# One pool of five PSUM banks in place of three fixed sets, and another way of rounding the ternary weights

## The diff under test

All PSUM uses but S and PV (psS, psO) draw from one pool of five banks. A loop over all ticks, run when the kernel is built, gives each use the bank that a table of holding times (`HOLD`) says comes free first, and `wait_for_bank` waits for the reader of the use that had this bank before. A use by the weights' sum is in the pool too. Each kind of use has its own semaphore for its release. The butterflies 6 to 11 of the feed-forward are spread (0.32 ticks apart and not 0.12), and other positions move by up to 2.2 ticks.

The weights' steps get positions of their own, from -8 to 46, with the first three loads at -40. A piece was rounded by two VectorE instructions (`is_lt` into a scratch tile, `is_gt` less that); it is now scaled and shifted by ScalarE in float32, clipped by VectorE, both in place, and shifted back and converted to fp8 by ScalarE.

```diff
-        psA = pb("psA", [128, 2, 512], F32)
+        POOLED = 5
+        ps = pb("ps", [128, POOLED, 512], F32)
         psS = pb("psS", [128, 2, 512], F32)
         psO = pb("psO", [128, 512], F32)
-        psX = pb("psX", [128, 512], F32)
-        psC = pb("psC", [128, 2, 512], F32)
 
 
...
-            PLACE += [(8 * j - 9.6, "a_row", j), (8 * j - 7.4, "a_maxrow", j)]
-        PLACE += [(-46, "a_load", 0), (-40, "a_stat", 0), (-39.5, "a_rstd", 0), (-38.7, "a_norm", 0),
-                  (-35.6, "a_chi", 0), (-33.8, "a_clo", 0), (-33, "a_xhi", 0), (-32.6, "a_xlo", 0)]
-        for p, pos in enumerate((20.4, 22.5, 29.5, 36.4)):
+            PLACE += [(8 * j - 9.2, "a_row", j), (8 * j - 7.6, "a_maxrow", j)]
+        PLACE += [(-46, "a_load", 0), (-40, "a_stat", 0), (-39.0, "a_rstd", 0), (-39.3, "a_norm", 0),
+                  (-35.4, "a_chi", 0), (-33.8, "a_clo", 0), (-33, "a_xhi", 0), (-30.4, "a_xlo", 0)]
+        for p, pos in enumerate((21.8, 22.6, 30.4, 37.1)):
...
-            PLACE.append(((53.8 + 0.45 * i if i < 6 else 59.2 + 0.12 * (i - 6) if i < 12 else 62.2 + 2.0 * (i - 12)), "c_fly", i))
-        for pos, name, q in ((62.8, "c_hT", 0), (64.0, "c_hT", 1), (65.1, "c_hT", 2), (65.3, "c_had2", 0), (66.0, "c_hT", 3),
-                             (67.0, "c_had2", 1), (67.5, "c_had2", 2), (69.1, "c_had2", 3)):
+            PLACE.append(((53.8 + 0.45 * i if i < 6 else 59.2 + 0.32 * (i - 6) if i < 12 else 62.2 + 2.0 * (i - 12)), "c_fly", i))
+        for pos, name, q in ((62.8, "c_hT", 0), (64.0, "c_hT", 1), (64.9, "c_hT", 2), (65.5, "c_had2", 0), (66.1, "c_hT", 3),
+                             (67.2, "c_had2", 1), (67.7, "c_had2", 2), (69.3, "c_had2", 3)):
             PLACE.append((pos, name, q))
-        PLACE.append((71.2, "c_hq", 0))
+        PLACE.append((70.9, "c_hq", 0))
         for q in range(FS):
-            PLACE += [(72.2 + 0.5 * q, "c_hqT", q), (74.1 + 0.55 * q, "c_down", q)]
-
-        LAG_ACT = {"a_proj": 0.6, "b_s": 0.65, "b_p": 0.9, "b_oT": 1.1, "c_zT": 0.8, "c_had": 1.6, "c_gate": 0.7, "c_hT": 0.7, "c_had2": 0.75}
-        LAG_DVE = {"a_proj": 1.0, "a_max": 0.55, "a_row": 0.3, "b_out": 0.7, "c_had": 0.6, "c_xqT": 0.45, "c_gate": 1.1, "c_up": 0.6, "c_had2": 1.3,
-                   "c_hqT": 0.4, "c_down": 1.9}
+            PLACE += [(72.3 + 0.5 * q, "c_hqT", q), (74.1 + 0.75 * q, "c_down", q)]
+
...
+        PLACE += [(-40.1, "w_load", 0), (-39.8, "w_load", 1), (-40.2, "w_load", 2)]
+        for m in range(3):
+            w_at, i = -8.0 + 17.0 * m, 5 * m
+            for k in range(4):
+                PLACE.append((w_at + 1.3 * k, "w_abs", i + k))
+            PLACE += [(w_at + 1.5, "w_load", i + 3), (w_at + 7.2, "w_sum", m), (w_at + 7.2, "w_scale", m)]
+            for k in range(1, 5):
+                PLACE += [(w_at + 7.0 + 2.0 * k, "w_round", i + k), (w_at + 8.3 + 2.1 * k, "w_cast", i + k)]
+                if i + k + 3 < 15:
+                    PLACE.append((w_at + 9.0 + 2.0 * k, "w_load", i + k + 3))
+        PLACE.append((46.0, "w_ready", 0))
+
+        LAG_ACT = {"w_round": -0.8, "a_proj": 0.6, "b_s": 0.65, "b_p": 0.9, "b_oT": 1.1, "c_zT": 0.8, "c_had": 1.6, "c_gate": 0.7, "c_hT": 0.7, "c_had2": 0.75}
+        LAG_DVE = {"w_sum": -0.5, "w_round": -0.0, "a_proj": 1.0, "a_max": 0.55, "a_row": 0.3, "b_out": 0.7, "c_had": 0.6, "c_xqT": 0.45, "c_gate": 1.1, "c_up": 0.6, "c_had2": 1.3,
+                   "c_hqT": 0.3, "c_down": 1.9}
         LAG_POOL = {"b_p": 2.5}
...
-        def c_bank_of(par, u):
-            return psC[:, (u + par * C_USES) % 2, :]
-
-        def c_free_count(u):
-
-            if u == C_USES - 1:
-                return y_done, 1, 1
-            mine = C_ORDER[u][0] in SCALAR_FREES
-            count = sum((name in SCALAR_FREES) == mine for name, _ in C_ORDER[:u + 1])
-            return (c_free_a, C_FREES_A, count) if mine else (c_free_v, C_FREES_V, count)
...
+        def released(name, i):
+
+            return {"a_proj": (proj_taken, J_USES, PROJ.index(i) + 1 if name == "a_proj" else 0),
+                    "a_max": (max_taken, M_USES, i + 1 if name == "a_max" else 0),
+                    "a_row": (row_taken, NP, i + 1 if name == "a_row" else 0),
+                    "b_oT": (ot_copied, NP, i + 1 if name == "b_oT" else 0),
+                    "b_out": (y1_done, 1, 1), "c_zT": (zt_copied, 1, 1), "c_had": (xq_done, 1, 1), "c_xqT": (xqt_done, 1, 1),
+                    "c_gate": (gate_done, FS, i + 1 if name == "c_gate" else 0),
+                    "c_up": (up_done, FS, i + 1 if name == "c_up" else 0),
+                    "c_hT": (ht_copied, FS, i + 1 if name == "c_hT" else 0),
+                    "c_had2": (had2_copied, FS, i + 1 if name == "c_had2" else 0),
+                    "c_hqT": (hqt_taken, FS, i + 1 if name == "c_hqT" else 0), "c_down": (y_done, 1, 1), "w_sum": (w_scaled, 3, i + 1 if name == "w_sum" else 0)}[name]
+
+        HOLD = {"w_sum": 2.0, "a_proj": 2.2, "a_max": 1.0, "a_row": 0.8, "b_oT": 1.0, "b_out": 3.0, "c_zT": 1.0, "c_had": 2.0, "c_xqT": 1.0,
+                "c_gate": 1.8, "c_up": 1.4, "c_hT": 1.1, "c_had2": 1.3, "c_hqT": 1.0, "c_down": 3.5}
+        STARTS = sorted([(pos % TICKS, int(pos // TICKS), name, i) for pos, name, i in PLACE
+                         if name in HOLD and not (name in ("b_out", "c_down") and i)], key=lambda e: round(e[0], 3))
+        BANK, USED_LAST = {}, {}
+        free_at, user = [0.0] * POOLED, [None] * POOLED
+        for t in range(-2, B + 3):
+            for pos, period, name, i in STARTS:
+                n = t - period
+                if 0 <= n < B and (n == 0 or name != "w_sum"):
+                    bank = free_at.index(min(free_at))
+                    BANK[name, i, n], USED_LAST[name, i, n] = bank, user[bank]
+                    user[bank] = (name, i, n)
+                    free_at[bank] = max(free_at[bank], TICKS * t + pos) + HOLD[name]
+
+        def bank_of(name, i, n):
+            return ps[:, BANK[name, i, n], :]
...
-        W_STEPS = [("w_load", 0), ("w_load", 1), ("w_load", 2)]
-        for m in range(3):
-            i = 5 * m
-            W_STEPS += [("w_abs", i), ("w_load", i + 3), ("w_abs", i + 1), ("w_abs", i + 2), ("w_abs", i + 3),
-                        ("w_scale", m)]
-            for j in range(1, 5):
-                W_STEPS += [("w_round", i + j)] + ([("w_load", i + j + 3)] if i + j + 3 < len(LOADS) else [])
-        W_STEPS.append(("w_ready", 0))
...
-            def weights(a, b):
-                for name, i in W_STEPS[a * len(W_STEPS) // (2 * TICKS):b * len(W_STEPS) // (2 * TICKS)]:
-                    if name in steps_of:
-                        steps_of[name](i)
-
-            def iteration(t, parity, check):
-                tick = 0
+            def iteration(t, parity):
                 for pos, offset, name, i in plan:
-                    if check and t in (-1, 0) and pos >= tick + 1:
-                        weights((t + 1) * TICKS + tick, (t + 1) * TICKS + int(pos))
-                        tick = int(pos)
-                    if not check or 0 <= t + offset < B:
+                    if 0 <= t + offset < B and (t + offset == 0 or not name.startswith("w_")):
                         steps_of[name](t + offset, (parity + offset) % 2, i)
-                if check and t in (-1, 0):
-                    weights((t + 1) * TICKS + tick, (t + 2) * TICKS)
 
             for t in range(-2, B + 2):
-                iteration(t, t % 2, True)
+                iteration(t, t % 2)
...
-            def w_scale(m):
+            def w_total(n, par, m):
 
                 dve.wait_ge(abs_done, 4 * (m + 1))
                 V.tensor_reduce(ws[:, 12:13], w_abs_sum[:], AX.X, ALU.add).then_inc(w_rowsum, 1)
+
+            def w_scale(n, par, m):
+
                 dve.wait_ge(w_sum, m + 1)
-                link(V.tensor_scalar(ws[:, m:m + 1], psC[:, 0, 0:1], 1.0 / (N * FF), Q_EPS, ALU.mult, ALU.max))
-                link(V.tensor_scalar(ws[:, 4 + m:5 + m], ws[:, m:m + 1], 0.5, None, ALU.mult))
-                link(V.tensor_scalar(ws[:, 8 + m:9 + m], ws[:, m:m + 1], -0.5, None, ALU.mult))
-
-            def w_round(i):
-                m, piece = LOADS[i]
-                t = piece_of(TERNARY[m][1], m, piece).rearrange("p a f -> p (a f)")
-                dve.wait_ge(raw_in[i % 3], 16 * (i // 3 + 1))
-                link(V.tensor_scalar(w_below, raw[i % 3], ws[:, 8 + m:9 + m], None, ALU.is_lt))
-                V.scalar_tensor_tensor(t, raw[i % 3], ws[:, 4 + m:5 + m], w_below, ALU.is_gt,
-                                       ALU.subtract, saturate=False).then_inc(raw_rounded, 1)
-                dve.wait_ge(raw_rounded, 4 * m + i % 5)
-
-            def w_finish(_):
-
+                link(V.tensor_scalar(ws[:, m:m + 1], bank_of("w_sum", m, 0)[:, 0:1], 1.0 / (N * FF), Q_EPS, ALU.mult, ALU.max))
+                V.reciprocal(ws[:, 8 + m:9 + m], ws[:, m:m + 1]).then_inc(w_scaled, 1)
+
+            def w_round(n, par, i):
+                m = LOADS[i][0]
```

(177 more changed lines are left out.)

73 lines of the change are left out of this document (32 added, 41 removed).

## What the kernel has to compute

```python
def reference(x, ctx_2048, g_xattn, g_ffn, L0_xattn_Wq, L0_xattn_Wkv, L0_xattn_Wout, L0_xattn_bout,
              L0_ffn_w_gate, L0_ffn_w_up, L0_ffn_w_down):
    # x, ctx_2048: (32, 128, 512) float32; Wq (512,128), Wkv (1024,128), Wout (128,512); w_gate, w_up (2048,512), w_down (512,2048)
    x = x + jnp.tanh(g_xattn[0]) * _L0_xattn_ref(_layernorm(x, axis=-1), ctx_2048, Wq, Wkv, Wout, bout)
    x = x + jnp.tanh(g_ffn[0]) * _L0_ffn_ref(_layernorm(x, axis=-1), w_gate, w_up, w_down)
    return x
...
    # _L0_xattn_ref, 8 heads of 64
        q = jnp.einsum('oc,bcn->bon', Wq, x)
        kv = jnp.einsum('oc,bcm->bom', Wkv, context)
        ...
        sim = jnp.einsum('bhdi,bhdj->bhij', q, k)
        attn = jax.nn.softmax(sim, axis=-1)
        out = jnp.einsum('bhij,bhdj->bhid', attn, v)
        out = jnp.transpose(out, (0, 1, 3, 2)).reshape(b, HIDDEN, -1)
        return jnp.einsum('oc,bcn->bon', Wout, out) + bout[None, :, None]
...
    # _L0_ffn_ref
        def act_quant(x):
            scale = 127.0 / jnp.clip(jnp.max(jnp.abs(x), axis=-1, keepdims=True), EPS)
            q = jnp.clip(jnp.round(x * scale), -128.0, 127.0) / scale
        ...
        def weight_quant(w):
            scale = jnp.clip(jnp.mean(jnp.abs(w)), EPS)
            q = jnp.clip(jnp.round(w / scale), -1.0, 1.0) * scale
        ...
        def h_bitlinear(x, w):
            xq = act_quant(fwht(x))          # fwht: normalized Walsh-Hadamard transform of the last axis
            wq = weight_quant(w)
            return jnp.einsum('bsh,oh->bso', xq, wq)
        gate = h_bitlinear(hidden_states, w_gate)
        up = h_bitlinear(hidden_states, w_up)
        return h_bitlinear(jax.nn.silu(gate) * up, w_down)
```

## Baseline

| what | value |
|---|---|
| time, median of 3 runs | 2544.77 us (2543.12 to 2546.93) |
| the profiled execution, its time and its span | 2544.98 us, 2543.1 us |
| TensorE (PE) busy | 2247.9 us, 88% |
| VectorE (DVE) busy | 2026.0 us, 80% |
| ScalarE (ACT) busy | 1695.2 us, 67% |
| GpSimd (POOL) busy | 1487.6 us, 58% |
| mean granted clock of TensorE | 0.942 |

### Profiler output for the unedited kernel

One profiled execution on the slowest core, in us unless ns is written; L12 is line 12 of the kernel. 1 busy time (PEld: TensorE's weight loads), 2 busy tenths in 40 slices (PEclk: granted clock), 3 DMA queues, 4 the chain that ended last, 5 costly groups with the idle time before them and its releaser, 6 DMA issues.

```text
span 2543.1 us, 57948 instructions
## 1 busy us (share of the span) xinstructions
PE 2247.9 (88%) x21510; PEld 1335.5 (53%) x21510; DVE 2026.0 (80%) x3822; ACT 1695.2 (67%) x2589; POOL 1487.6 (58%) x1382
## 2 busy tenths in 40 slices
PE   3668999999999989999999999998999999899986
PEld 0335555555555655555555555565555555555553
DVE  6778888788888778888878888877888887888865
ACT  2657767766766766776776676676677677667661
POOL 0566656665666566565666566656656566656560
PEclk7779999999999999999999999999999999999998
DMA  6421212112122221221211212222122121121200
GB/s 204 145 55 50 60 52 63 51 46 57 51 57 58 55 52 47 57 58 51 64 51 47 55 51 58 57 55 52 50 55 56 51 64 51 47 55 51 52 9 9
DMA packets 144646, 146.81 MB, mean 58 GB/s; under 512 B 28912, under 2 KB 127984, under 8 KB 143088
## 3 DMA queue, kind: packets, MB, share of 16 engines
q1 hardware_dynamic: 144368, 143.11, 20.9%
HBM read 33.69 MB, written 8.39 MB: 17 GB/s over the span
## 4 chain that ended last, share of the span: by engine, by line
PE 59%; DVE 17%; issue 11%; POOL 10%; ACT 2%; DMA 0%; SPq 0%; DVEq 0%; POOLq 0%; ACTq 0%
POOL P_hl L466 7%; PE psA L846 7%; DVE neg_max L552 5%; PE psS L867 5%; PE psC L941 5%; PE psS L866 5%; PE psC L969 5%; PE psC L992 5%; PE psX L903 4%; PE psO L882 4%; PE psO L884 3%; PE psO L883 3%; PE psA L791 3%; DVE hb L647 3%; PE psA L792 2%
## 5 line engine op out<-in xcount | busy, mean ns | idle before, releaser
L466 POOL TENSOR_TENSOR P_hl<-P,P_hl 128x512 f16<-128x512 f32 x1024 | 1227.0, 1222 | 594.8 <-ACT P_hl L746 594.0
L552 DVE TENSOR_REDUCE neg_max<-psA 128x1 f16<-128x512 f32 x1024 | 696.8, 687 | 312.4 <-PE psA L846 311.0
L739 ACT ACTIVATE P<-psS 128x512 f32<-128x512 f32 x1024 | 612.3, 598 | 400.1 <-PE psS L867 365.8
L746 ACT CAST P_hl<-P 128x1024 f16<-128x1024 f32 x512 | 536.1, 1047 | 31.4 <-ACT P L739 0.4
L846 PE MATMUL psA<-k,q 128*128 128x512 f16 x1024 | 409.3, 400 | 162.3 <-DVE neg_max L552 85.2
L882 PE MATMUL psO<-v_hi,P_hl 128*128 128x65 f16 x4096 | 442.7, 197 | 39.5 <-DVE O L574 25.7
L882 PEld LDWEIGHTS psO<-v_hi,P_hl 128*128 128x128 f16 x4096 | 387.2, 100 | 126.2 <-DVE O L574 85.7
L884 PE MATMUL psO<-v_hi,P_hl 128*128 128x65 f16 x4096 | 442.3, 197 | 0.0
L883 PE MATMUL psO<-v_lo,P_hl 128*128 128x64 f16 x4096 | 441.9, 196 | 0.0
L867 PE MATMUL psS<-q,k 65*128 65x512 f16 x1024 | 407.4, 398 | 0.0
L883 PEld LDWEIGHTS psO<-v_lo,P_hl 128*128 128x128 f16 x4096 | 385.6, 100 | 41.0 <-issue 1.9
(11 more groups left out here) (126 smaller groups left out, 3449.8 us busy)
## 6 DMA issues: line engine op xcount, KB each, us to landing
q<-qk SPq DMA_DIRECT2D x768, 64.0 KB, 2.0
k<-qk SPq DMA_DIRECT2D x768, 64.0 KB, 2.0
xt<-in_x SPq DMA_DIRECT2D x32, 256.0 KB, 2.8
ct<-in_ctx SPq DMA_DIRECT2D x32, 256.0 KB, 2.9
out_y<-yo SPq DMA_DIRECT2D x32, 256.0 KB, 2.0
hb<-in_w_gateT SPq DMA_DIRECT2D x4, 1024.0 KB, 6.9
hb<-in_w_upT SPq DMA_DIRECT2D x3, 1024.0 KB, 5.1
hb<-in_w_downT SPq DMA_DIRECT2D x3, 1024.0 KB, 5.5
```

The source lines that it names most:

```text
L466: G.tensor_tensor(P_hl[:, h % 2, 1, 2 * pr + k, :], P[:, c % 2, k * N:k * N + N], P_hl[:, h % 2, 0, 2 * pr + k, :], ALU.subtract).then_inc ...
L552: V.tensor_reduce(neg_max[:, i // NT, i % NT:i % NT + 1], a_bank("a_max", i), AX.X, ALU.max, negate=True).then_inc(max_taken, 1)
L739: S.activation(P[:, c % 2, (jt % 2) * N:(jt % 2 + 1) * N], psS[:, u % 2, :], ACT.Exp).then_inc(p_done, 1)
L746: S.copy(P_hl[:, h % 2, 0, 2 * pr:2 * pr + 2, :], P[:, c % 2, :].rearrange("p (t i) -> p t i", t=2)).then_inc(p_hi, 1)
```

## Measured

Change in run time: -2.5%.

The changed kernel takes 2482.1 us (median of 4 runs, 2481.13 to 2483.08) against 2545.85 us of the kernel before on the same chip: ratio 0.9753, 95% interval 0.9737 to 0.9768. The prediction of 2430 us (2385 to 2500) had the sign and the range right and nearly twice the gain: 63.8 us measured (2545.85 - 2482.1), 115 us forecast (2545 - 2430).

The account below looks back on a forecast made before the run. TensorE was taken to set the steady batch (busy 67.6 of about 74 us), stopping while psA banks wait for VectorE. 2545 - 110 (31 batches) - 8 (start) = 2427, stated as 2430 us; range 2385 to 2500 us.

Parts of the forecast that it names:

- 3.6 of the 4.8 us a batch: Steady batches: of TensorE's 4.8 us wait for the psA banks, 3.6 us would go, about 110 us over 31 batches.
- the start: First batch: stage B stays near 92 us, bound by ScalarE at about 89 us; the ticks before it give about 8 us.
- VectorE has about 13 us to spare in a batch, so it can catch up: Steady batch: TensorE runs one or two maxima further ahead on five shared banks while VectorE, with 13 us spare, catches up.
- That the pool alone would gain: Steady part: five shared banks give the gain of about 110 us over 31 batches; the change removes no work there.
- The way to the other side: Pool: a maximum tied to a late-held bank; 3 us more a batch, start 20 us longer, about 2650 us; slower 0.09.

## Review

### Why the prediction was right in direction and too large

**The main cause.** The shared pool takes away the waits that it was to take away, and VectorE's backlog brings them back one buffer further on. In the kernel before TensorE waited 4.9 us in a batch for the two banks of the projections and the maxima (the prediction had 4.8); with the pool those waits are nil, and it waits 5.2 us in a batch for psO, the single bank outside the pool in which attention's PV products are summed. Its reader is VectorE too, full in that stretch (4.97 of 5 us), with the feed-forward's butterflies (the additions and subtractions of its Walsh-Hadamard transform) ahead in its queue. TensorE's idle time did not change: 6.01 us a batch before, 5.95 after. These are means over 28 batches, from the second y1 (VectorE's step after the output projection) to the 30th. "At half clock" is TensorE's busy time while its granted clock was 0.5.

| kernel | a batch | PE idle | in pieces | PE busy | of it at half clock |
|---|---|---|---|---|---|
| before | 75.04 us | 6.01 us | 9.4 | 69.03 us | 5.20 us |
| the change | 73.60 us | 5.95 us | 3.0 | 67.64 us | 4.34 us |
| pool, old positions | 75.13 us | 7.91 us | 5.0 | 67.22 us | 2.86 us |
| new positions, banks in fixed sets | 78.52 us | 9.21 us | 9.0 | 69.31 us | 6.45 us |
| the change, head 5's read of psO earlier | 75.14 us | 7.58 us | 4.0 | 67.56 us | 3.86 us |
| the change, two butterflies cut ahead of that read | 75.11 us | 5.84 us | 3.0 | 69.27 us | 7.80 us |
| the change, two butterflies cut behind it | 73.37 us | 5.49 us | 2.0 | 67.88 us | 4.97 us |

The rows of the first two (length, busy PE, PEld, DVE, ACT, POOL, PE clock, DMA):

```profile
255.63:2356.75 2101.12, 1932.86 (x18820) 1159.22 (x18818) 1713.05 (x3304) 1460.39 (x2240) 1290.36 (x1204) 0.96 0.21 54
241.93:2302.70 2060.77, 1894.04 (x18817) 1172.65 (x18816) 1734.94 (x3304) 1446.27 (x2240) 1273.18 (x1205) 0.96 0.22 55
```

**"3.6 of the 4.8 us a batch": the term that was mis-sized.** It measured 1.4 us on average (1.7 us between the distances found most often). From the first y1 to the last that made 45.4 us and not 110; the start gave 15.5 us and not 8, which is how 118 us forecast became 63.8. Nearly all of it, 1.39 us, is the same matmuls taking less time; only 0.06 us is less idle time. Two things shorten them.

The smaller one is the clock. This is the kernel before behind its stall:

```profile
1271.00:1276.00 5.00, 2.27 (x31) 1.25 (x30) 4.96 (x8) 3.25 (x5) 2.45 (x2) 0.92 0.01 1
1276.00:1281.00 5.00, 4.95 (x34) 2.64 (x34) 4.37 (x7) 2.23 (x3) 1.84 (x2) 0.50 0.00 0
1281.00:1286.00 5.00, 4.97 (x48) 3.16 (x48) 3.37 (x6) 4.42 (x8) 3.67 (x3) 0.90 0.11 26
```

Before, the idle time came in pieces, the clock fell to half behind them, and TensorE worked at half speed for 5 us and more (4.95 busy at 0.50). With the pool most of the idle time is one piece of 5.3 us, and in many batches the clock falls within it (0.63 us busy at 0.60 in those 5 us), so that part of the time at 1.2 GHz costs nothing because nothing runs. At half clock the matmuls of 512 columns start about twice as far apart as at full (here of the change, at full and at half):

```profile
1239.24 0.38 PE L825 MATMUL ps<-k,q 128*128 128x512 f16 x1
1239.46 0.38 PE L845 MATMUL psS<-q,k 128*128 128x512 f16 x1
1246.68 0.62 PE L825 MATMUL ps<-k,q 128*128 128x512 f16 x1
1247.09 0.63 PE L845 MATMUL psS<-q,k 128*128 128x512 f16 x1
```

Half of the busy time at half clock is then what the clock costs, an estimate: 2.6 us a batch before and 2.2 after, so 0.4 of the 1.4 us. In single batches it swings from 1.6 to 3.0 us before and from 1.4 to 2.9 after, because the fall does not come at the same point of each batch. The same sum is 3.9 us for the change with two butterflies cut to one column ahead of the read of psO, 1.7 us more than in the change; that is why it is slower by 1.5 us a batch although its idle time is no longer.

The larger one, the other 0.96 us, fits the number of pieces. A matmul of 512 columns lasts 0.38 us in the trace and the next starts 0.22 us after it; where TensorE stops, the last 0.16 us are not covered by a next one and count as busy. With 6.4 pieces fewer a batch that is 1.0 us, an estimate. The other kernels go along: busy time less the clock's cost is 65.4 to 65.5 us at 2 or 3 pieces, 65.6 at 4, 65.8 at 5, 66.1 at 9 and 66.4 at 9.4. No run varied the pieces alone.

The Trainium skill ("TensorE: Matmul & The Clock Gate", Terms) puts the penalty of a cold clock at the throttled time times one minus the clock's share. The clock was low for 6.0 us a batch before, 6.2 after and 6.8 in the kernel with the pool at the old positions: by that rule 3.0, 3.1 and 3.4 us, against 2.6, 2.2 and 1.4 by the busy time. The traces agree only as far as TensorE is busy while the clock is low.

**"VectorE has about 13 us to spare in a batch, so it can catch up": the step that failed.** The spare time is real (60.8 us busy in 74) and lies elsewhere. From some 10 us ahead of the stall to its end VectorE has next to no idle time (of the seven slices of 2 us ahead of the read of psO the least shows 1.92 us busy). TensorE runs ahead until something needs VectorE's answer, and a pool only decides which buffer that is. With head 5's read of psO moved up, VectorE's work unchanged, the wait for psO shrank to 1.1 us a batch and the transposes of the maxima and the projections waited 6.3 us; the kernel took 2528.8 us, 46.7 us more than the change.

**That the pool alone would gain: wrong.** The prediction gave all the steady gain to the pool and nothing to the moved positions. With the new weights' steps alone the kernel took 2537.5 us; with the pool added at the old positions 2534.7 us; with the new positions in fixed sets 2638.9 us; with both 2482.1 us. One alone gains 3 us, the other costs 101 us, together they gain 55 us. At the old positions six butterflies stand ahead of the read of psO (a stall of 6.9 us); spread, four do (5.3 us). With the new positions in fixed sets TensorE waits 4.2 us a batch for the transposes of the maxima, 2.3 for the maxima and 1.8 for psO; which of the moved positions does this is not shown. That the time fell into the range of 2385 to 2500 us is therefore luck in part: what the prediction priced, the pool and the weights, took 2534.7 us by itself, outside it.

**VectorE's work grows in the stretch: not foreseen.** A butterfly of 512 columns takes 0.68 us while GpSimd is idle and 1.33 us on average while it works throughout (from 1200 to 1500 us of the kernel after, 20 and 12 of them). In the changed kernel more of them meet GpSimd's subtractions: all butterflies together went from 386.4 to 429.2 us. With the pool at the old positions they take 425.6 us, so this comes with the pool and not with the spread. The Trainium skill ("SBUF — State Buffer", Who interferes with whom) says that a VectorE tensor_tensor with both inputs in SBUF contends with GpSimd's reads, and calls the ports that they share an exclusive lock. The trace agrees that such a pair slows VectorE down, by 0.65 us here; who held what, it does not show.

**The start: the mechanism right, the gain larger.** The prediction had ScalarE at 89 us in the first batch's stage B, that stage near 92 us, and 8 us gained in the ticks ahead of it. Measured: 89.0 us busy in 94 us, and the ticks ahead gave 17.1 us (the first S matmul at 54.4 us, before at 71.6); 15.5 us of it are left at the first y1. Put into the kernel before by themselves, the new weights' steps are worth 8.1 us in the end: 13.5 us earlier at the first y1, and 5.0 us of it given back in the next interval.

**The way to the other side** (a use tied to a bank that is late, 2650 us) did not come: at the pool's banks only 3.7 us of waits in 700 us are listed. A time near it, 2638.9 us, came with the banks in fixed sets at the new positions.

Not settled: why the idle time comes in one piece or in many cannot be read from a position table; it was measured for these arrangements and is not explained for others. Nor is it settled why three of them, with 5.84, 7.58 and 7.91 us idle a batch, all keep the same distance of 75.1 us, at which the falls of the clock also follow each other. The clock and the schedule may hold each other there; until that is separated, a difference of a microsecond a batch between two arrangements is not the price of the step that was moved.

### What to carry to other kernels

When TensorE waits for a buffer that a busy engine has to free, more buffers help only if that engine catches up before the next thing of its that TensorE needs; look at the reader's idle time in that very stretch, not over the period, and name the next buffer it frees. Judge a stall by its idle time, by the number of its pieces and by the busy time at low clock behind it: the same idle time in one piece can cost less than in several. Take such sums over many batches, since one batch of each kernel would have put the clock's share at 1.3 us instead of 0.4. Change the pool and the schedule together and measure each alone, since here one was worth 3 us and the other did harm without its partner.

### What the runs showed of the hardware

- TensorE's granted clock fell from full (2.4 GHz) to half (1.2 GHz) once in each steady batch of the eight kernels, with few exceptions. In the 5 us before a fall TensorE had been busy 3.0 us (before) or 1.5 us (the change), both medians of 28. The clock stayed low for 3.4 or 6.8 us (before, the change) or mostly 10.2 us (two butterflies cut ahead of the read; fixed sets), also while TensorE was busy again.
- With two butterflies cut ahead of psO's read the change went 31.7 us slower, with two cut behind it 11.3 us faster. The clock's cost a batch was 3.9 and 2.5 us, by the busy time at half clock; it is as large as the changes of the stall.
- A VectorE float32 tensor_tensor of 128x512 took 0.68 us alone and 1.33 us on average beside a running GpSimd tensor_tensor.
- TensorE's busy time in the trace holds 0.16 us of each stop (a matmul of 512 columns lasts 0.38 us, the next starts 0.22 us after it; an estimate), so many short waits cost more than their idle time says.
